# Two transformer layers: one row's attention beside the feed-forward part of the row before it

## The edit

The pair becomes 16 half-trips `n` of one row each and one more pass. In pass `n` row `n` does its attention while the row before it, `n - 1`, does its hidden units (12 products at the places of `HIDDEN_AT`) and its second feed-forward product; at the end of the pass the projections of row `n + 1` begin. An attention step holds four heads of one window of one row. PSUM is dealt out by use: two banks of scores, two for transposes, one for outputs and three that projections and hidden units share. Hidden units leave PSUM by plain copies (`take_out`), and Gelu and the gating run later from SBUF in one group. The queries are no longer divided by their lengths; the inverse lengths are the exponential's scale of each row, and the row maxima are multiplied by them (`scaled_bias`). The affine step of the normalisation goes from VectorE to ScalarE. The first projection of the next row is issued ahead of the last two output products (`attended`). The last, short unit of 42 hidden units becomes a full one that overlaps the unit before it, with zero rows in the second weight. The probabilities have two buffers in place of three, and `FLIP_LAG, OUT_LAG` are 2 and 3 in place of 3 and 4.

```diff
-        FLIP_LAG, OUT_LAG = 3, 4
...
+        probs = sb("probs", [P, 2, 2, 2, 2 * P])
+        probsT = sb("probsT", [P, 2, 2, 4, P])
...
+        score_bank = [ps(f"score{i}") for i in range(2)]
+        turned_banks = ctx.enter_context(nc.psum_tensor("l_turned", [P, 2, L], F32))
+        turned_bank = [turned_banks[:, a, :] for a in range(2)]
+        out_bank = ps("out")
+        free_bank = [ps(f"free{i}") for i in range(3)]
...
+        def place(n):
+            pair, s = divmod(n, NS)
+            return s, pair, pair // PAIRS, pair % PAIRS
+        FLIP_LAG, OUT_LAG, SPAN = 2, 3, 9
+        HIDDEN_AT = ((0, 1), (2, 3), (4, 5), (6,), (7,), (8,), (9,), (10,), (11,))
...
-                            normalise(dve, s, t, 0).then_inc(q_rotated[s], 1)
...
+                def row_max(n, j):
+                    s, pair, _, _ = place(n)
+                    J = n * STEPS + j
+                    width = (1 + min(step_of(j)[1], 1)) * P
+                    ban = g.mask[:, 3 - width // P:3, :].rearrange("p a b -> p (a b)")
+                    if j == 0:
+                        dve.wait_ge(qkT_psum[s], pair * (2 * NT) + 2)
+                    if J >= 2:
+                        dve.wait_ge(pT_psum, J - 1)
+                    def scaled_bias(r):
+                        dve.wait_ge(nmax_ready, 4 * J + 2 * r + 2)
+                        cp, w = step_of(j)
+                        unit = inv[s][:, w, 4 * cp:4 * cp + 4].rearrange("p (h r) -> p r h", r=2)
+                        dve.scalar_tensor_tensor(nmax[:, j, r, :], nmax[:, j, r, :], -1.0, unit[:, r, :], ALU.mult, ALU.mult).then_inc(bias_ready, 1)
+                    for r in range(2):
+                        dve.wait_ge(scores_ready, 2 * J + r + 1)
                         for h in range(2):
+                            dve.tensor_tensor_reduce(probs[:, j % 2, r, h, 0:width], score_bank[r][:, 2 * P * h:2 * P * h + width], ban, 1.0, -3e38,
+                                                     ALU.add, ALU.max, nmax[:, j, r, h:h + 1]).then_inc(nmax_ready, 1)
+                            if r and h == 0:
+                                scaled_bias(0)
+                    scaled_bias(1)
...
+                def take_out(n, k):
+                    s, pair, _, _ = place(n)
+                    c = k // 2
+                    dve.wait_ge(a_psum[s], pair * UC + c + 1)
+                    dve.tensor_copy(uT[s][:, c, :], free_bank[k % 3][:]).then_inc(a_out[s], 1)
...
+                def gated(n, c):
+                    s, pair, layer, _ = place(n)
+                    if c == 0:
+                        dve.wait_ge(b1_in, 16 * (layer + 1))
+                        dve.wait_ge(a_out[s], pair * UC + UC)
+                    dve.wait_ge(gate_ready[s], pair * UC + c + 1)
+                    dve.scalar_tensor_tensor(uT[s][:, c, :], uT[s][:, c, :], b1[:, 0, c:c + 1], gate[s][:, c, :],
+                                             ALU.add, ALU.mult).then_inc(u_done[s], 1)
...
+                for n in range(HALVES + 1):
+                    att, ffn, more = n < HALVES, n > 0, n + 1 < HALVES
+                    for p in range(SPAN):
+                        if att:
+                            if p == STEPS:
+                                invert_sums(n, p - 1)
+                            if 0 <= p - FLIP_LAG < STEPS:
+                                pT_out(n, p - FLIP_LAG)
+                            if 0 < p < STEPS:
+                                invert_sums(n, p - 1)
+                            if p < STEPS:
+                                row_max(n, p)
+                        if ffn:
+                            for k in HIDDEN_AT[p]:
+                                if k % 2:
+                                    take_out(n - 1, k)
+                        if n == LAST and 3 <= p < 3 + PIECES:
+                            low_weights(1, p - 3)
+                    if ffn:
+                        gated(n - 1, 0)
+                        gated(n - 1, 1)
+                    if att:
+                        pT_out(n, STEPS - 1)
+                    if ffn:
+                        low_units(n - 1, 0)
+                    if more:
+                        low_parts(n + 1)
+                    if ffn:
+                        gated(n - 1, 2)
+                        low_units(n - 1, 1)
+                        gated(n - 1, 3)
+                        low_units(n - 1, 2)
+                    if att:
+                        residual(n, 0)
+                    if ffn:
+                        gated(n - 1, 4)
+                        low_units(n - 1, 3)
+                    if att:
+                        residual(n, 1)
+                    if ffn:
+                        gated(n - 1, 5)
+                        low_units(n - 1, 4)
+                        low_units(n - 1, 5)
+                    if more:
+                        turn(n + 1, 0, 0)
+                        turn(n + 1, 0, 1)
+                    if att:
+                        residual(n, 2)
+                        residual(n, 3)
+                    if more:
+                        norms(n + 1, 0)
+                        invert(n + 1, 0)
+                    if ffn:
+                        add_rows(n - 1, 0)
+                    if att:
+                        measure(n)
+                    if ffn:
+                        add_rows(n - 1, 1)
+                    if att:
+                        norm(n)
+                    if ffn:
+                        add_rows(n - 1, 2)
+                        add_rows(n - 1, 3)
+                    if more:
+                        rotations(n + 1, lambda: low_rows(n))
+                    elif att:
+                        low_rows(n)
...
+                def exps(n, j):
+                    s = place(n)[0]
+                    J = n * STEPS + j
+                    cp, w = step_of(j)
+                    width = (1 + min(w, 1)) * P
+                    for r in range(2):
+                        act.wait_ge(bias_ready, 2 * J + r + 1)
                         for h in range(2):
+                            head = 4 * cp + 2 * h + r
+                            a = probs[:, j % 2, r, h, 0:width]
+                            act.activation(a, a, ACT.Exp, bias=nmax[:, j, r, h:h + 1], scale=inv[s][:, w, head:head + 1],
+                                           accum_out=rsum[:, j % 2, r, h:h + 1]).then_inc(probs_ready, 1)
...
+                def take_out(n, k):
+                    s, pair, _, _ = place(n)
+                    c = k // 2
+                    act.wait_ge(g_psum[s], pair * UC + c + 1)
+                    act.activation(gate[s][:, c, :], free_bank[k % 3][:], ACT.Copy).then_inc(g_out[s], 1)
...
+                def gelu(n, c):
+                    s, pair, layer, _ = place(n)
+                    if c == 0:
+                        act.wait_ge(b1_in, 16 * (layer + 1))
+                        act.wait_ge(g_out[s], pair * UC + UC)
+                    act.activation(gate[s][:, c, :], gate[s][:, c, :], ACT.Gelu, bias=b1[:, 1, c:c + 1]).then_inc(gate_ready[s], 1)
...
+                def project(n, t):
+                    s, pair, _, _ = place(n)
+                    for i in range(3):
+                        if t == 0 and i == 0:
                             pe.wait_ge(yT_split[s], pair * (DC + 1) + DC + 1)
+                        if t == 0 and n % (LAST + 1) == 0:
+                            pe.wait_ge(w_low, n // (LAST + 1) * PIECES + DC * (i + 1))
+                        if t == 0 and i == 2 and n >= NS:
+                            pe.wait_ge(a_out[s], pair * UC)
+                        elif t and i < 2:
+                            pe.wait_ge(turned[s], pair * (6 * NT) + 6 * (t - 1) + 3 * (i + 1))
+                        elif t:
                             pe.wait_ge(v_ready[s], pair * NT + t)
                         for c in range(DC):
+                            last = product(free_bank[i][:], [a[:, c, t * P:(t + 1) * P] for a in (yT[s], part[s])],
                                            [wqkv[k][:, c, i * INNER:(i + 1) * INNER] for k in (1, 0)], c == 0, c == DC - 1)
                         last.then_inc(qkv_psum[s], 1)
...
+                def rotations(n, between):
+                    project(n, 1)
+                    between()
+                    flip_qk(n, 0)
+                    project(n, 2)
+                    flip_qk(n, 1)
+                    project(n, 3)
...
+                def hidden(n, k):
+                    s, pair, layer, _ = place(n)
+                    c, i = k // 2, 1 - k % 2
+                    if k == 0:
+                        pe.wait_ge(hT_ready[s], pair * DC + DC)
+                        pe.wait_ge(w1_split, layer + 1)
+                    if k >= 3:
+                        pe.wait_ge((g_out, a_out)[(k - 3) % 2][s], pair * UC + (k - 3) // 2 + 1)
+                    elif n + 1 < HALVES:
+                        m, m_pair = place(n + 1)[0:2]
+                        if k < 2:
```

(193 more changed lines are left out.)

923 lines of the change are left out of this document (423 added, 500 removed).

## What the kernel has to compute

```python
def local_attention(q, k, v):
    ...
    sim = jnp.einsum('bhwid,bhwjd->bhwij', bq, bk)
    ...
    mask = (i < j) | (i > j + WINDOW) | (j == -1)
    sim = jnp.where(mask, -jnp.finfo(sim.dtype).max, sim)
    attn = jax.nn.softmax(sim, axis=-1)
    out = jnp.einsum('bhwij,bhwjd->bhwid', attn, bv)
    return out.reshape(b, h, n, d)
...
    def _layer(x, wqkv, qs, ksc, wo, lg, lb, w1, b1, w2, b2):
        b, n, _ = x.shape
        h = shift_token(x)
        qkv = h @ wqkv
        q, k, v = jnp.split(qkv, 3, axis=-1)
        to_heads = lambda t: t.reshape(b, n, HEADS, DIM_HEAD).transpose(0, 2, 1, 3)
        q, k, v = (to_heads(q), to_heads(k), to_heads(v))
        q = l2norm(q) * qs
        k = l2norm(k) * ksc
        q, k = rotary_xpos(q, k)
        o = local_attention(q, k, v)
        o = o.transpose(0, 2, 1, 3).reshape(b, n, INNER)
        x = x + o @ wo
        h = shift_token(x)
        mu = h.mean(-1, keepdims=True)
        var = h.var(-1, keepdims=True)
        h = (h - mu) / jnp.sqrt(var + 1e-05) * lg + lb
        h = h @ w1 + b1
        a, g = jnp.split(h, 2, axis=-1)
        h = a * jax.nn.gelu(g, approximate=False)
        x = x + h @ w2 + b2
        return x
    for l in range(DEPTH):
        x = _layer(x, wqkv[l], q_scale[l], k_scale[l], wo[l], ln_g[l], ln_b[l], w1[l], b1[l], w2[l], b2[l])
...
x = x + _L0_attn_ref(_layernorm(x, axis=-1), L0_attn_W_Q, L0_attn_W_K, L0_attn_W_V)
x = x + _L0_ffn_ref(_layernorm(x, axis=-1), L0_ffn_Wr, L0_ffn_br, L0_ffn_W1, L0_ffn_b1, L0_ffn_W2, L0_ffn_b2)
x = x + _L1_attn_ref(_layernorm(x, axis=-1), L1_attn_Wqkv, L1_attn_Wo)
x = x + _L1_ffn_ref(_layernorm(x, axis=-1), L1_ffn_wqkv, L1_ffn_q_scale, L1_ffn_k_scale, L1_ffn_wo, L1_ffn_ln_g, L1_ffn_ln_b, L1_ffn_w1, L1_ffn_b1, L1_ffn_w2, L1_ffn_b2)
```

## The kernel as it stood

| what | value |
|---|---|
| time, median of 3 | 2702.2 us (2699.67 to 2704.85) |
| the profiled execution's own time | 2705.34 us |
| its span | 2703.6 us |
| TensorE (PE) busy | 2339.8 us (87%) |
| VectorE (DVE) busy | 1578.7 us (58%) |
| ScalarE (ACT) busy | 1204.0 us (45%) |
| GpSimd (POOL) busy | 963.3 us (36%) |
| mean granted TensorE clock | 0.914 of full speed |

### Its profile

How to read it: one execution, slowest core, us unless ns; L and a number is a source line. 1 busy time by engine, 2 the same in 40 slices (tenths; PEclk the granted TensorE clock), 3 DMA queues, 4 the chain that set the end, 5 groups by cost and what they waited for, 6 DMA issues and landing times.

```text
span 2703.6 us, 45404 instructions
## 1 busy us (share of the span) xinstructions
PE 2339.8 (87%) x15746; PEld 1763.0 (65%) x15746; DVE 1578.7 (58%) x4884; ACT 1204.0 (45%) x3055; POOL 963.3 (36%) x1367
## 2 busy tenths in 40 slices
PE   7999699977887878767898898898887988988988
PEld 4666599965363545435666676686676766866766
DVE  4565422225658576647558558576675585675754
ACT  1121133325746555644625537337345364372362
POOL 2222122214443343324615326235155262462442
PEclk9999699987888878788898999998989989999999
DMA  3232311121010100012000000000010101001000
GB/s 124 94 109 93 104 36 36 39 72 32 3 61 5 48 19 32 2 44 78 2 24 8 17 16 1 17 16 34 24 49 17 32 1 32 16 2 32 16 2 32
DMA packets 75794, 96.24 MB, mean 36 GB/s; under 512 B 6141, under 2 KB 68946, under 8 KB 75314
## 3 DMA queue, kind: packets, MB, share of 16 engines
q1 hardware_dynamic: 70642, 81.72, 9.1%
q0 software_dynamic: 3408, 9.31, 1.3%
q10 hardware_dynamic: 1520, 2.31, 0.2%
HBM read 62.51 MB, written 30.28 MB: 34 GB/s over the span
## 4 chain that ended last, share of the span: by engine, by line
PE 30%; DVE 14%; POOL 4%; issue 3%; ACT 3%; DVEq 0%; POOLq 0%
PE l_bank L1968 6%; PE l_bank L1969 5%; PE l_bank L1970 5%; PE l_bank L2075 4%; POOL l_probs L1613 3%; DVE l_work L1690 3%; DVE l_ss L1671 2%; PE l_bank L2010 2%; PE l_turned L2028 2%; PE l_bank L2044 2%; DVE l_probs L1688 1%; DVE l_probs L1709 1%; PE l_turned L1968 1%; PE l_turned L1970 1%; PE l_turned L1969 1%
## 5 line engine op out<-in xcount | busy, mean ns | idle before, releaser
L1613 POOL TENSOR_SCALAR l_probs<-l_probs,l_rinv 128x256 f32<-128x256 f32 (+1 forms) x512 | 222.0, 451 | 128.1 <-DVE l_rinv L1714 126.9
L1051 DVE CUSTOM_DVE_ANT_0 c_raw<-cbank,c_later 128x256 f32<-128x256 f32 (+3 forms) x512 | 218.7, 487 | 74.6 <-PE cbank L1238 73.9
L1887 ACT ACTIVATE l_probs<-l_probs,l_nmax 128x256 f32<-128x256 f32 (+1 forms) x512 | 238.9, 474 | 0.0
L1154 ACT ACTIVATE c_cprobsT<-cbank 128x384 f32<-128x384 f32 (+1 forms) x384 | 180.9, 525 | 91.7 <-PE cbank L1264 91.6
L1709 DVE CUSTOM_DVE_ANT_0 l_probs<-l_bank,mask 128x256 f32<-128x256 f32 (+1 forms) x512 | 169.1, 387 | 38.0 <-PE l_bank L2010 26.7
L1597 POOL TENSOR_TENSOR l_work<-l_work 128x512 f32<-128x512 f32 x64 | 83.1, 1298 | 272.2 <-DVE l_work L1690 271.3
L953 POOL TENSOR_SCALAR_AFFINE_SELECT c_cprobsT<-c_cprobsT 128x256 f32<-128x256 f32 x256 | 99.1, 409 | 160.9 <-ACT c_cprobsT L1154 158.5
L1933 ACT ACTIVATE l_v<-l_bank,l_b 128x512 f32<-128x512 f32 (+1 forms) x96 | 66.0, 688 | 194.3 <-PE l_bank L1970 194.3
L2010 PE MATMUL l_bank<-l_kT,l_flipped 64*128 64x256 f32 (+1 forms) x1024 | 152.3, 419 | 0.0
L718 PE MATMUL h_bank<-m_xsT,m_w1s 128*128 128x128 f32 x1248 | 148.1, 278 | 0.4 <-issue 0.4
L1968 PE MATMUL l_bank<-l_part,l_w_high 128*128 128x512 f32 (+1 forms) x288 | 123.6, 429 | 25.8 <-DVE l_yT L1780 25.8
(11 more groups left out here) (274 smaller groups left out, 6257.9 us busy)
## 6 DMA issues: line engine op xcount, KB each, us to landing
w<-in_W1T SPq DMA_DIRECT2D x8, 1024.0 KB, 8.0
w<-in_W2T SPq DMA_DIRECT2D x8, 1024.0 KB, 11.4
l_came<-y_d SPq DMA_DIRECT2D x16, 512.0 KB, 4.2
ys_d<-m_y SPq DMA_DIRECT2D x39, 128.0 KB, 1.7
xn_d<-a_prods SPq DMA_DIRECT2D x8, 512.0 KB, 3.5
c_came<-x_d SPq DMA_DIRECT2D x8, 512.0 KB, 4.9
y_d<-c_raw SPq DMA_DIRECT2D x8, 512.0 KB, 3.7
y_d<-l_probs SPq DMA_DIRECT2D x8, 512.0 KB, 2.9
```

Source lines behind the costliest of these rows:

```text
L1051: last = dve.tensor_tensor_reduce(raw[:, CHUNKS - NS + s, h * 2 * P:h * 2 * P + wide], score_place("scores", u, s)[:, h * 2 * P:h * 2 * P ...
L1154: act.activation(probsT[s][:, c % 2, i, k0:k0 + w], turned_place(j, s)[:, 0:w], ACT.Exp).then_inc(probs_ready[s], 1)
L1613: pool.tensor_scalar(probs[s][:, held(u), h, 0:n], probs[s][:, held(u), h, 0:n], rinv[s][:, u, h:h + 1], 1.0, ALU.mult, ALU.mult)\
L1887: act.activation(probs[s][:, held(u), h, 0:n], probs[s][:, held(u), h, 0:n], ACT.Exp, bias=nmax[s][:, u, h:h + 1], scale=-1.0, accum_out=r ...
```

## A guess before measuring

TensorE was taken to bound the two layers, though not everywhere. Sixteen passes of 86 us replace 1464 us with 1376 us, and filling and draining adds 25 us: 2702 - 88 + 25 gives 2640 us, range 2565 to 2715 us.

## On the chip

Faster: a run takes 2.6% less time than it did.

The changed kernel takes 2632.95 us (median of 4, 2630.97 to 2634.55), the kernel before 2701.89 us. The ratio is 0.9744, 95% interval 0.9727 to 0.9761: 69 us faster.

A forecast was written before the change was run, and what follows sets the result against it.

The forecast's parts named there:

- the narrow stages: Between projection and attention, and in the normalisation: both rows pass together, leaving TensorE idle some 10 us per row.
- TensorE's work, estimated at 79 us per row: In the two layers: TensorE's work per row at full clock, 79 us, against 81.7 us busy at clock 0.94.
- A pass of 86 us: In the layers after the change: 79 us of TensorE work plus 7 us idle per row.
- the forecast 88 us: Over the layers: sixteen passes take 1376 us in place of 1464 us, so 88 us come off.
- The period before: In the two layers before the change: a trip takes 183.0 us, 91.5 us per row.
- Filling and draining at 25 us: At the pipeline's start and end: filling and draining costs about 25 us more.
- The place of the remaining idle time: In the next row's rotation, paced by VectorE's turning and summing, and at the attention steps' start: 7 us per row.
- VectorE off the bound at 60 us per row: Across a pass: VectorE's gains and losses leave its sum near 60 us per row, not the bound.
- The copies of hidden units (128x512): On VectorE: six copies gained per row, 617 ns each.
- The small multiplications of the maxima: On VectorE: 16 small multiplications gained per row, about 162 ns each.
- The serial round as the way to a slower kernel: In the attention steps: a serial round over four engines makes a pass 91 us, ending at 2720 us; slower had 0.19.

## Afterwards

### Why the prediction was right, and which terms it missed

**The main cause.** In the kernel before both rows of a pair passed the narrow stages together, and TensorE stood at 4 to 6 us busy in 8 there, with the granted clock down to 0.50. In the kernel after, matmuls of another row stand beside each such stage. TensorE's waits in the normalisation fall from 38.2 to 1.5 us in 12 rows, those in the rotation from 30.6 to 23.6 us, and the clock in the layers rises from 0.94 to 0.99. This comparison of the two profiles is the evidence for the normalisation; no run moved that stage alone. What makes the offset pay is shown by a run: one row's hidden units lie between the attention steps of the next, and with them and their copies put into one block the kernel took 2839.5 us in place of 2633.0, 5% more than the kernel before, with the clock in the layers at 0.91 and the steps at 4.5 us each. Even with the hidden units spread, the waits of the attention steps and their output products are no smaller than before (43.6 us before, 54.4 after): there the hidden units keep a loss away rather than make the gain. The Trainium skill, page "Perfetto Trace Analysis", section "Optimization Strategy", says that interleaving regimes with different contended engines may help; here it did only with the matmuls placed between the steps, 2633.0 us against 2839.5.

**TensorE's work, estimated at 79 us per row: right.** It was 81.8 us before and is 78.5 us after. The count of matmuls is the same, and 81.8 us x 0.94 / 0.99, an estimate from the two granted clocks, gives 77.7 us: the clock accounts for the difference. A busy time read at a throttled clock is not a lower bound.

**A pass of 86 us: right to 0.9 us.** It is 85.1 us, with 6.6 us of TensorE idle where 7 us were forecast. Sixteen rows gain 100 us in place of the forecast 88 us. The period before, 91.5 us in the forecast, is 91.4 us when it is read from load to load of a pair's first row.

**Filling and draining at 25 us: mis-sized.** It cost 35 us. At the start, where there are no hidden units, TensorE is busy 70.66 of 101.8 us at a mean clock of 0.72. At the end, from the last residual on, one row alone goes through the feed-forward part: 55.6 us, 39.7 us of them busy. The forecast gave no working for its 25 us. The clock is a part of the cost: where the queries were divided on VectorE again, the same 458 matmuls of the start took 63.54 us at a clock of 0.82. This miss of 10 us and the 12 us that the passes gained beyond the forecast hide each other in the total, 2640 us forecast and 2633 us measured; that the total came out so close is luck.

**The place of the remaining idle time: half right.** The rotation was named; its wait is 2.0 us per pass. The largest wait was not named: attention outputs have one bank, and TensorE waits 3.0 us per pass for ScalarE to copy it out. ScalarE had no term in the forecast, and its work grew most, from 44.1 to 53.7 us per row. Its exponentials cost 91 ns more with a scale per row, and with the queries divided on VectorE again, so without that scale, the wait was 20.3 us in 12 passes in place of 36.2. The loads of its function tables also doubled with one row per pass, from 18 to 36 in 12 rows, 1283 ns each.

**VectorE off the bound at 60 us per row: right, with wrong parts.** It is 60.1 us. The copies of hidden units (128x512) took 681 ns, not 617: the 617 ns were the mean of a group with two shapes, of which the 128x512 copies alone took 689 ns. The small multiplications of the maxima took 265 ns, not the 162 ns of a reciprocal; what other groups lost made up for it.

**The serial round as the way to a slower kernel: a real cost, hidden.** Each attention step passes TensorE, VectorE, ScalarE and GpSimd one after the other. With all hidden units in one block TensorE stood idle 15.9 us per pass, in place of 6.6, and most of it waiting for the end of this round (122.6 us in 12 passes, in place of 11.8). The spread hidden units cover most of it.

**The other named parts of the change.** With the queries divided on VectorE again the kernel took 2627.2 us, 5.8 us less; so the lengths in the exponential's scale are no source of the gain and rather cost a little, in the start (101.8 us with them, 94.9 us without). With the first projection of the next row put behind the last output products it took 2670.5 us: this order is worth 37.6 us, more than half of the measured gain, because the projection runs while the output products wait for ScalarE's copy (their wait went from 3.1 to 31.2 us in 12 passes). The prediction had no term of its own for it. The costs of undoing the parts don't add up to the gain: each is measured with the others in place. What the plain copies of hidden units, the grouped Gelu, the affine step on ScalarE, the two buffers of probabilities and the shorter lags bring or cost by themselves was not run.

**What the difference of the two profiles also holds.** The spans differ by 71.9 us, the layers from their first load by 65.1 us. Of the other 6.8 us, 4.8 us arose in phases that the change leaves alone (their last normalisation begins at 1208.2 and 1203.4 us), and 2.0 us in that the rows are now loaded ahead of the weights. The 4.8 us need not be the change's: with the same code ahead of the layers their first load stood at 1208.3 us in the kernel after and at 1212.4 us with the hidden units in one block.

### What to carry to other kernels

Where two streams go through the same stages in lockstep, look for the stages in which the busiest engine idles, and whether its clock falls there: both are paid, and an offset between the streams can win both back. The offset alone isn't enough; the independent matmuls have to stand between the waits in the engine's own order, also a small group right ahead of a known wait. Count the first and the last pass by themselves, at the lower clock that they may get (0.72 in the start here).

### What the runs showed that was not expected

GpSimd's division of the keys (128x512) took 1044 ns in the kernel after, and 1521 ns with the queries divided on VectorE again, at about the same time as the keys; VectorE's own division took between 692 and 1617 ns by tile. In the kernel before, which divides the queries on VectorE too, GpSimd took 1533 ns. The first three groups are of the run with the queries divided on VectorE, the last of the kernel after.

```profile
L1529 POOL TENSOR_TENSOR l_work<-l_work,l_inv 128x512 f32<-128x512 f32 x26 | 39.6, 1521 | 9.3 <-DVE l_inv L1728 9.3
...
L1735 DVE TENSOR_TENSOR l_y<-l_y,l_inv 128x512 f32<-128x512 f32 x13 | 21.0, 1617 | 1.7 <-DVE l_inv L1728 0.5
...
L1735 DVE TENSOR_TENSOR l_probs<-l_probs,l_inv 128x512 f32<-128x512 f32 x13 | 9.0, 692 | 1.4
```
```profile
L1529 POOL TENSOR_TENSOR l_work<-l_work,l_inv 128x512 f32<-128x512 f32 x26 | 27.1, 1044 | 9.2 <-DVE l_inv L1728 9.2
```

The Trainium skill, page "SBUF — State Buffer", section "Who interferes with whom", states that a VectorE instruction with two inputs in SBUF contends with a GpSimd instruction that reads SBUF. The durations agree with it; no run here took the two apart in time with nothing else changed.
